# Expert outputs scattered by choice, batch and token instead of gathered back

**Profile.** How to read it: one execution, slowest core, us unless ns; L and a number is a source line. 1 busy time by engine, 2 the same in 40 slices (tenths; PEclk the granted TensorE clock), 3 DMA queues, 4 the chain that set the end, 5 groups by cost and what they waited for, 6 DMA issues and landing times.

```text
span 798.4 us, 12007 instructions
## 1 busy us (share of the span) xinstructions
PE 676.3 (85%) x4229; PEld 542.2 (68%) x4235; DVE 510.6 (64%) x1041; ACT 416.1 (52%) x779; POOL 249.6 (31%) x276
## 2 busy tenths in 40 slices
PE   0789999861899999999398999999999799799975
PEld 0588777651777777769296888978887387566542
DVE  3886677366565665625768777467775535677684
ACT  2604466444465565533228777468786532455543
POOL 2000642133132222107306747228373001122232
PEclk9988899775899999999599999999999999999997
DMA  8563943398667556569410133222368962111000
GB/s 249 207 231 110 328 122 85 106 387 310 226 204 249 166 170 192 170 223 291 127 31 5 58 83 76 62 49 62 93 195 222 367 229 74 53 54 40 14 14 30
DMA packets 80988, 119.09 MB, mean 149 GB/s; under 512 B 40649, under 2 KB 61053, under 8 KB 77345
## 3 DMA queue, kind: packets, MB, share of 16 engines
q1 hardware_dynamic: 77793, 109.80, 42.8%
q0 software_dynamic: 3136, 8.53, 4.2%
HBM read 97.24 MB, written 27.62 MB: 156 GB/s over the span
## 4 chain that ended last, share of the span: by engine, by line
PE 53%; issue 15%; DVE 12%; ACT 7%; POOL 5%; DMA 5%; ACTq 1%; SPq 0%; DVEq 0%; POOLq 0%
PE PS L148 12%; PE PS L150 11%; PE PS L149 11%; PE PS L1302 3%; PE PS L1363 3%; PE PS L1479 3%; POOL wraw L898 3%; PE PS L1664 3%; ACT w_hi L951 2%; DMA raw<-wkv_in 2%; DMA yg<-ys_scratch,slots 2%; PE PS L1687 1%; PE PS L1346 1%; DVE xt_lo L1720 1%; POOL yg L862 1%
## 5 line engine op out<-in xcount | busy, mean ns | idle before, releaser
L898 POOL TENSOR_TENSOR wraw<-wraw,rinv 128x361 f32<-128x361 f32 (+1 forms) x104 | 80.6, 788 | 104.8 <-DVE rinv L1883 104.0
L1726 DVE TENSOR_TENSOR w_lo<-w,w_hi 128x1408 fp32r<-128x1408 f32 x40 | 64.8, 1621 | 39.4 <-ACT w_hi L951 39.4
L1040 ACT ACTIVATE wraw<-PS,nmx 128x361 f32<-128x361 f32 (+1 forms) x104 | 58.6, 565 | 23.4 <-DVE nmx L1890 20.8
L1890 DVE TENSOR_REDUCE nmx<-PS 128x1 f32<-128x361 f32 (+1 forms) x104 | 54.5, 527 | 22.5 <-PE PS L150 22.0
L926 POOL TENSOR_TENSOR wraw<-gs,us 128x352 f32<-128x352 f32 (+1 forms) x28 | 26.7, 955 | 133.7 <-ACT gs L1217 106.4
L855 POOL DMA_INDIRECT xb<-xn_scratch,rows x20 | 35.0, 1751 | 103.2 <-PE PS L1274 100.1
L1893 DVE TENSOR_TENSOR pt_lo<-PS,pt_hi 128x384 fp32r<-128x384 f32 (+1 forms) x104 | 55.3, 532 | 14.3 <-ACT pt_hi L1046 13.3
L951 ACT CAST w_hi<-w 128x1408 fp32r x40 | 54.7, 1369 | 18.2 <-issue 9.9
L148 PE MATMUL PS<-w_hi,xt_hi 128*128 128x352 f32 x160 | 56.9, 356 | 6.0 <-DVE xt_lo L1720 5.8
L1479 PE MATMUL PS<-ident,wraw 128*128 128x128 f32 x312 | 51.9, 275 | 4.8 <-POOL wraw L898 2.8
L1302 PE MATMUL PS<-w,ht 128*128 128x512 f32 (+1 forms) x120 | 54.9, 593 | 0.6 <-DVE ht L1738 0.6
(11 more groups left out here) (274 smaller groups left out, 1854.8 us busy)
## 6 DMA issues: line engine op xcount, KB each, us to landing
w<-w_in SPq DMA_DIRECT2D x20, 768.0 KB, 5.7
w<-w_in SPq DMA_DIRECT2D x8, 1408.0 KB, 11.3
fq_raw<-foldq_in SPq DMA_DIRECT2D x6, 1088.0 KB, 8.1
cx_raw<-tile_scratch SPq DMA_DIRECT2D x6, 1024.0 KB, 5.1
ys_scratch<-yb SPq DMA_DIRECT2D x20, 256.0 KB, 5.7
ctx_scratch<-ctxo SPq DMA_DIRECT2D x24, 192.0 KB, 1.9
fp_raw<-foldp_in SPq DMA_DIRECT2D x6, 640.0 KB, 5.2
wraw<-wup_in SPq DMA_DIRECT2D x12, 256.0 KB, 4.3
```

Source lines behind the costliest of these rows:

```text
L898: pool.tensor_tensor(P1[slot][0:rows, 0:NK], P1[slot][0:rows, 0:NK], rinv[0:rows, jj, t:t + 1].broadcast_to((rows, NK)), ALU.mult).then_in ...
L1040: act.activation(P1[weights_slot(m, t)][r, 0:NK], PS[r, scores_bank(m, t), 0:NK], ACT.Exp, bias=nmx[r, jj, t:t + 1], accum_out=rsum[r, jj, ...
L1726: dve.tensor_tensor(WL[which][:, :], w12_of(dve_wlo.e, which), WH[which][:, :].bitcast(F32), ALU.subtract) \
L1890: dve.tensor_reduce(nmx[r, jj, t:t + 1], PS[r, scores_bank(m, t), 0:NK], AX.X, ALU.max, negate=True).then_inc(C["max"], 1)
```

**Timings so far.**

| | before |
|---|---|
| time, median of 3 runs | 793.67 us (793.0 to 801.0) |
| the profiled execution | 800.24 us, span 798.4 us |
| granted TensorE clock, mean | 0.936 |
| PE busy | 676.3 us (85%) |
| DVE busy | 510.6 us (64%) |
| ACT busy | 416.1 us (52%) |
| POOL busy | 249.6 us (31%) |
| DMA, mean over the span | 149 GB/s |
| chain: DMA `yg<-ys_scratch,slots` | 2% |

**Reference program.**

```python
def _L0_ffn_ref(x, Wg, W1, W2, W3):          # 8 experts, hidden width 352
    scores = jnp.einsum('btd,ed->bte', x, Wg)
    topk_s, topk_i = jax.lax.top_k(scores, 2)
    probs = jax.nn.softmax(topk_s, axis=-1)
    onehot = (topk_i[..., None] == jnp.arange(E)).astype(x.dtype)
    w = jnp.einsum('btk,btke->bte', probs, onehot)
    y = jnp.zeros_like(x)
    for e in range(E):
        h = silu(jnp.einsum('btd,hd->bth', x, W1[e])) * jnp.einsum('btd,hd->bth', x, W2[e])
        y = y + w[..., e:e + 1] * jnp.einsum('bth,dh->btd', h, W3[e])
    return y
...
x = x + _L0_xattn_ref(_layernorm(x), ctx, ...)
x = x + _L0_ffn_ref(_layernorm(x), ...)
x = x + _L1_xattn_ref(_layernorm(x), ctx, ...)   # queries of 16 heads from x, rotary keys from ctx
x = x + _L1_ffn_ref(_layernorm(x), ...)          # quantized
```

**Modification.** Outputs go by an indirect DMA of GpSimd to row (choice + 1) * 800 + batch * 100 + token of a larger `ys_scratch`; unused places go to row 0. The rows of a batch and choice then lie together, and SyncE loads them with plain DMAs. For this TensorE and VectorE compute one more table, `dest`. SyncE's list is put in another order: two fold weights, cosine and sine tables and the first keys' input, then (when all scatters have landed) the rows of batches 0 to 3, fold weights 5 to 7, the rows of batches 4 to 7. VectorE's list takes `weigh` of the first batches earlier between its fold steps, and those of batches 5 to 7 with the first queries; ScalarE takes the first square root one fold step earlier.

```diff
-        ys_scratch = nc.dram_tensor("ys_scratch", [NBLK * 128, D], F32, kind="Internal").ap()
+        ys_scratch = nc.dram_tensor("ys_scratch", [(TOPK + 1) * B * T, D], F32, kind="Internal").ap()
...
-            def store_block(i):
-                sp.wait_ge(E["yb"], i + 1)
-                sp.dma_start(ys_scratch[i * 128:(i + 1) * 128], YB[i % 2][:, :]).then_inc(E[f"ys{i % 2}"], 16)
-
-            sp.wait_ge(E["route"], 2)
+            sp.wait_ge(E["route"], 1)
...
                 load_block(i)
-                store_block(i - 2)
+
+            def load_foldq(k):
+                sp.dma_start(FQR[k][:, :, :], foldq_d[k]).then_inc(FOLDQ[k], 16)
+
+            def load_rows(b):
+                for k in range(TOPK):
+                    at = ((k + 1) * B + b) * T
+                    sp.dma_start(YG[TOPK * b + k][:, :], ys_scratch[at:at + T]).then_inc(YGS[b], 16)
+
             sp.wait_ge(E["ups"], NBLK)
-            for k in range(3, 5):
-                sp.dma_start(FQR[k][:, :, :], foldq_d[k]).then_inc(FOLDQ[k], 16)
-            store_block(NBLK - 2)
-            store_block(NBLK - 1)
-            for k in range(5, NP1):
-                sp.dma_start(FQR[k][:, :, :], foldq_d[k]).then_inc(FOLDQ[k], 16)
+            load_foldq(3)
+            load_foldq(4)
+            sp.wait_ge(E["yps"], NBLK)
             sp.dma_start(cosr[:, :, :], cos_d).then_inc(C["cs"], 16)
             sp.dma_start(sinr[:, :, :], sin_d).then_inc(C["cs"], 16)
...
             load_kv(0, 0)
             load_kv(1, 1)
+            for j in range(2):
+                sp.wait_ge(E[f"ys{j}"], 16 * NBLK // 2)
+            for b in range(B // 2):
+                load_rows(b)
+            for k in range(5, NP1):
+                load_foldq(k)
+            for b in range(B // 2, B):
+                load_rows(b)
...
+            pool.tensor_copy(tok_of[:, 0:B, 2 * NBLK:3 * NBLK], in_blk[:, 0:B, :]).then_inc(E["cast_pad"], 1)
+            pool.tensor_tensor(tok_of[:, B:KB_, 2 * NBLK:3 * NBLK], in_blk[:, B:KB_, :], in_blk[:, B:KB_, :], ALU.add).then_inc(E["cast_pad"], 1)
+
+            def store_block(i):
+                pool.wait_ge(E["yb"], i + 1)
+                if i > 0:
+                    pool.wait_ge(E[f"ys{(i - 1) % 2}"], 16 * ((i - 1) // 2 + 1))
+                pool.indirect_dma_start(ys_scratch, bass.IndirectOffsetOnAxis(ap=dest[:, i:i + 1], axis=0),
+                                        YB[i % 2][:, :], None).then_inc(E[f"ys{i % 2}"], 16)
...
                 pool.indirect_dma_start(XB[i % 2][:, :], None, xn_scratch,
                                         bass.IndirectOffsetOnAxis(ap=rows[:, i:i + 1], axis=0)).then_inc(XS[i % 2], 16)
-
-            for j in range(2):
-                pool.wait_ge(E[f"ys{j}"], 16 * NBLK // 2)
-            for b in range(B):
-                for k in range(TOPK):
-                    pool.indirect_dma_start(YG[TOPK * b + k][:, :], None, ys_scratch,
-                                            bass.IndirectOffsetOnAxis(ap=slots[:, k, b:b + 1], axis=0)).then_inc(YGS[b], 16)
+                if i == 4:
+                    pool.wait_ge(E["route"], 3)
+                if i >= 4:
+                    store_block(i - 4)
+            for i in range(NBLK - 4, NBLK):
+                store_block(i)
...
-                if i == NP1 - 2:
+                if i == NP1 - 3:
                     lnc_std(act, 0)
...
+            pe.wait_ge(E["cast_pad"], 7)
+            for kb in range(TOPK * B):
+                last = pe.matmul(PS[:, 0, 0:NBLK], at_pos[:, kb, :], tok_of[:, kb, 2 * NBLK:3 * NBLK],
+                                 start=(kb == 0), stop=(kb == TOPK * B - 1))
             last.then_inc(E["ranks"], 1)
...
+            dve.scalar_tensor_tensor(row_f[:, :], row_b[:, :], float(T), PS[:, 3, 0:NBLK], ALU.mult, ALU.add).then_inc(g, 1)
+            dve.wait_ge(g, 40)
+            dve.wait_ge(E["ranks"], 4)
+            dve.scalar_tensor_tensor(dest[:, :], PS[:, 0, 0:NBLK], float(B * T), row_f[:, :], ALU.mult, ALU.add) \
                 .then_inc(E["route"], 1)
...
             dve_fold(dve, 0, 0)
-            dve_fold(dve, 1, 1)
-            dve.wait_ge(C["krh"], 1)
-            dve.tensor_tensor(WKL[:, :, :], kr_raw[:, :, :], WKH[:, :, :].bitcast(F32), ALU.subtract).then_inc(C["krl"], 1)
-            dve_fold(dve, 2, 2)
...
             weigh(0)
+            dve_fold(dve, 1, 1)
+            weigh(1)
+            dve_fold(dve, 2, 2)
+            dve.wait_ge(C["krh"], 1)
+            dve.tensor_tensor(WKL[:, :, :], kr_raw[:, :, :], WKH[:, :, :].bitcast(F32), ALU.subtract).then_inc(C["krl"], 1)
+            weigh(2)
             dve_fold(dve, 3, 3)
-            weigh(1)
-            dve_fold(dve, 4, 0)
-            weigh(2)
             weigh(3)
             lnc_moments(dve, 0)
-            dve_fold(dve, 5, 1)
+            dve_fold(dve, 4, 0)
             lnc_rstd(dve, 0)
             normalise(dve, 2, 0)
             normalise(dve, 2, 1)
+            dve_fold(dve, 5, 1)
             weigh(4)
             dve_fold(dve, 6, 2)
-            weigh(5)
             dve_fold(dve, 7, 3)
...
-                if k < 2:
-                    weigh(6 + k)
-                if k == 1:
+                if k < 3:
+                    weigh(5 + k)
+                if k == 2:
                     lnc_moments(dve, 1)
-                if k == B // 2 - 2:
+                if k == B // 2 - 1:
                     lnc_rstd(dve, 1)
```

More of the change, by code:

```diff
@@ L168, in build_kernel @@
         probs = sb("probs", [T, 4, B])
-        slots = sb("slots", [T, TOPK, B], U32)
         blk_e = sb("blk_e", [1, NBLK], I32)
         rows = sb("rows", [128, NBLK], U32)
+        dest = nc.alloc_sbuf_tensor_at("dest", [128, NBLK], U32, offset=TABLE_AT)
         wg = [sb("wg_raw", [128, KC, NE])] + [sb(f"wg_{n}", [128, KC, NE], F32R) for n in ("hi", "lo")]
@@ L253, in build_kernel @@
         row_b = at("row_b", [128, NBLK], ROUTE_AT + 2304)
+        row_f = at("row_f", [128, NBLK], ROUTE_AT + 2432)
         at_pos = at("at_pos", [T, TOPK * B, 128], FQ_AT, BF16)
         in_blk = at("in_blk", [T, TOPK * B, NBLK], FQ_AT + 8 * D, BF16)
-        tok_of = at("tok_of", [T, TOPK * B, 2 * NBLK], FQ_AT + 8 * D + 2 * TOPK * B * NBLK, BF16)
+        tok_of = at("tok_of", [T, TOPK * B, 3 * NBLK], FQ_AT + 8 * D + 2 * TOPK * B * NBLK, BF16)
         PREP_AT = MOE_AT + 4 * D
@@ L392, in build_kernel @@
         XSTORED, XLOADED, MOVED, MOVED_LAST = A["x2"], A["x"], E["w12"], W["scst"]
-        YGS = [W[f"yg{i}"] for i in range(3)] + [E["xs0"], E["xs1"]] + [W[f"yg{i}"] for i in range(3, 6)]
-        YGS_FROM = [0] * 3 + [16 * NBLK // 2] * 2 + [0] * 3
+        YGS = [W[f"yg{i}"] for i in range(6)] + [W["lt0"], W["lt1"]]
         FOLDQ = [C["fq0"]] * 3 + [A["wctx"], A["wwkv"], A["wwq"], A["wwo"], E["consts"]]
@@ L598, in plain_tile @@
             return PLAIN[n // 2 % 2][:, a:a + w]
+        YGS_FROM = [0] * 6 + [16 * sum(len(parts(m, wraw)) for m in range(j, B + 1, 2) if m not in (2, 3)) for j in range(2)]
         OUTS = [sem("out_stored0"), sem("out_stored1")]
@@ L722, in load_foldp @@
                 sp.dma_start(FPR[i][:, :, :], foldp_d[i]).then_inc(O[f"fp{i % 4}"], 16)
-            for j in range(2):
-                sp.wait_ge(E[f"ys{j}"], 16 * NBLK // 2)
             def store_ctx(n, g):
@@ L844, in _ @@
                                    route[:, RT_BID:RT_BID + B, None].broadcast_to((T, B, NBLK)), ALU.mult).then_inc(E["cast_pad"], 1)
+            pool.tensor_copy(tok_of[:, 0:B, 2 * NBLK:3 * NBLK], in_blk[:, 0:B, :]).then_inc(E["cast_pad"], 1)
[6 more added lines that the diff above has]
+                                        YB[i % 2][:, :], None).then_inc(E[f"ys{i % 2}"], 16)
             pool.wait_ge(E["xnst"], 16 * B)
-            pool.wait_ge(E["route"], 3)
+            pool.wait_ge(E["route"], 2)
             pool.wait_ge(W["mul"], TURNED[B + 1])
@@ L1144, in _ @@
             act_sub(B)
-            act.wait_ge(E["route"], 2)
+            act.wait_ge(E["route"], 1)
             act.wait_ge(E["xnst"], 16 * B)
@@ L1289, in pe_htp @@
             if i == 0:
-                pe.wait_ge(E["cast_pad"], 7)
+                pe.wait_ge(E["cast_pad"], 9)
             wait(pe, E["h"], i + 1)
@@ L1588, in _ @@
                     pe.wait_ge(E["picked"], 3 + kb // 4)
-                last = pe.matmul(PS[:, 3, 0:2 * NBLK], at_pos[:, kb, :], tok_of[:, kb, :], start=(kb == 0), stop=(kb == TOPK * B - 1))
+                last = pe.matmul(PS[:, 3, 0:2 * NBLK], at_pos[:, kb, :], tok_of[:, kb, 0:2 * NBLK], start=(kb == 0), stop=(kb == TOPK * B - 1))
+            last.then_inc(E["ranks"], 1)
+            pe.wait_ge(E["cast_pad"], 7)
+            for kb in range(TOPK * B):
+                last = pe.matmul(PS[:, 0, 0:NBLK], at_pos[:, kb, :], tok_of[:, kb, 2 * NBLK:3 * NBLK],
+                                 start=(kb == 0), stop=(kb == TOPK * B - 1))
             last.then_inc(E["ranks"], 1)
             pe.wait_ge(E["w12"], 16 * NE)
-            pe.wait_ge(E["route"], 3)
```

(11 more changed lines are left out.)

**Predicted.** TensorE was taken to bound the kernel, running dry between experts and second attention. Queries 6.4 us earlier, against 1 us of routing and up to 1 us for later batches, perhaps some clock back: 5.5 us off, 788 us, range 777 to 800.

**Effect.** Slower: a run takes 1.2% more time than it did.

| | before | after |
|---|---|---|
| time, median | 796.01 us (6 runs, 793.0 to 801.0) | 808.01 us (6 runs, 804.11 to 808.81) |
| ratio, 95% interval | | 1.0121 (1.0092 to 1.015) |
| profiled execution | 800.24 us, span 798.4 us | 804.66 us, span 802.9 us |
| granted TensorE clock, mean | 0.936 | 0.924 |

The change makes the kernel slower by 1.2%, about 9.6 us by the ratio; the two medians lie 12.0 us apart. The two traces differ by 4.4 us only: the profiled execution of before lies near the top of its range of times, that of after near the bottom of its own.

What follows compares the result with a forecast made beforehand.

Steps and rivals of the forecast that it cites:

- The folds end about 3.5 us later, near 383.: Between experts and queries: three fold weights, 3.3 MB, load behind four batches' rows until 379, so folds end near 383.
- Queries 6.4 us earlier than before.: Second attention: with the sixteen gathers removed, transposes of batches 2 and 3 near 387.5, queries at 390 instead of 396.4.
- A shorter idle stretch of TensorE may win back some clock.: Between experts and second attention: TensorE idles for less time, which may win back some clock; no size given.
- The second half of the batches costs "up to 1 us".: Behind the first queries: the second half of the batches arrives later, a loss of up to 1 us.
- Removing the gathers brings rows earlier.: Behind the experts: eight plain loads, 1.6 MB at about 280 GB/s, bring four batches by 367; a gather landed at 380.8.
- The routing costs 1 us.: Ahead of the experts: the longer routing costs an estimated 1 us.
- Nothing was expected of the experts' loop.: Experts' loop: nineteen of the twenty scatters that replace stores run under the experts' matmuls; no gain or loss was counted.
- The strongest way to the other side: Scatters: 960 unused places write row 0, 13 us a block, last lands near 380, 808 us; slower by over 1%: 0.18.

Runs made afterwards that it cites:

- a second kernel: The changed kernel with fold weights 5 to 7 loaded right after the last expert matmul, ahead of the wait for the scatters and all rows; 798.38 us, ratio 1.0013.

**Why the prediction was wrong.**

The forecast was 788 us, 5.5 us off the 793.67 known then; measured were 808.01 us, 1.0121 times before. The main cause: loading three fold weights behind the scatters and behind eight row loads made TensorE wait 7.6 us for the weight of fold step 5, and in that wait its granted clock fell from 2.4 to 1.2 GHz. Steps 5 to 7 then took 21.6 us instead of 11.4. With nothing changed but sixty useless matmuls in that wait, the clock stayed up, these steps took 11.4 us and the kernel 799.87 us. With thirty of them, which left 2.2 us of the wait, the clock fell and the kernel took 805.23 us. With the three loads put ahead of the rows it took 798.38 us, though there another wait, of 2.3 us, was followed by the low clock. The second cause is separate: the new order in which VectorE weighs the last batches cost 5.1 us between the first and the fifth query.

- **"The folds end about 3.5 us later, near 383."** The step that failed. From the last expert output to the end of the folds the forecast had 28.6 us (383 - 354.4), against 24.9 before; measured were 43.0 (346.7 to 389.7). The 18.1 us more than before are 7.8 by which step 5 began later, 7.6 of them waiting, plus 10.2 of slow matmuls, but for a rounding. The larger error is the clock: the forecast let the steps behind the wait run at their old pace, a term put at nothing, and it measured 10.2 us. The smaller is the wait. The forecast went by the landing of the last weight and did not lay that of the first late weight beside the time at which step 5 wants it, 13.6 us behind the last output (368.0 - 354.4). By the forecast's own figures (rows there by 367, then 1.09 MB at 280 GB/s) this weight would land 16.5 us behind the last output, an estimate; it came after 21.4. Of these 4.9 us, 1.8 are the scatters': the last landed 7.9 us behind the last output and not 6.1, as each waits for the one before it.
- **Queries 6.4 us earlier than before.** With the folds late they began 6.8 us later, 52.8 us behind the last expert output against 46.0.
- **"A shorter idle stretch of TensorE may win back some clock."** The wrong way round. Before, the idle stretch of 7.0 us lay behind the folds, and the low clock fell on a stretch where TensorE was busy for 7.5 of 17.1 us. The change moved the wait ahead of 21.6 us of unbroken work, and the low clock lasted 37.5 us, 31.0 of them busy.
- **The second half of the batches costs "up to 1 us".** It cost 5.1 us between the first and the fifth query, and the cause wasn't the arrival of rows: with VectorE's order for these batches put back, and the loads left as changed, that stretch took 10.8 us instead of 15.7, and the kernel 800.79 us.
- **Removing the gathers brings rows earlier.** Right: the first batch was weighed 12 us behind the last expert output, before 16. This gain was real, and the wait that it removed (7.0 us ahead of the transposes) went too. But that wait was cheaper than the one that took its place.
- **The routing costs 1 us.** It can't be told from the spread: up to the first expert output the traces with the change need 213.9 to 216.8 us, those of before 216.3 and 217.2. From the router's probabilities to the first gather of tokens it is 11.9 to 12.4 us with the change, and 11.4 and 12.2 before.
- **Nothing was expected of the experts' loop.** It became 5.3 us shorter, 138.1 to 132.9. ScalarE's register read of the expert number no longer took up to a microsecond, and before, the blocks with a long read were the long ones (0.73 to 1.12 us of reading, 7.50 to 7.88 us a block, against 7.18 to 7.20 with a short one). What made the read long wasn't separated. Without this gain the change would have lost more.
- **The strongest way to the other side** was given as 808 us, by scatters of unused places to one row that take 13 us a block. The number was met by luck and not by this mechanism: scatters landed in 3.2 to 8.4 us.

With both moves together, fold weights first and the old order of the second half, the kernel took 793.46 us, ratio 0.9962 (0.9934 to 0.9989). So scatter and plain loads aren't slower than store and gather; the order of loads and of VectorE's list around them was. What is left open: of the 9.6 us of the ratio the stages of one pair of traces, at an equal first stage, show 6.8 (6.8 + 5.1 - 5.3 + 0.2). No trace explains the rest; executions of one kernel spread over 4.7 us (after) and 8.0 us (before) in the same runs.

Rows and fold weights got in each other's way in both orders. With the rows first, the weight of step 5 was issued behind them at 357.7 us and took 10.4 us to land, against 8.1 before. With the weights first, the first batch waited 11.19 us for its rows, and little of that was a place in line behind the weights: the rows were there 4.6 us after their issue, against 3.9 with the rows first. But they are issued only when the last scatter has landed, and that was 12.3 us behind the last output instead of 7.9. That the scatters were slowed by the weights under way with them is likely, but not shown apart.

The Trainium skill, page "DMA: Bandwidth & Descriptors", section "Two DMAs through the same engine are not ordered", says that descriptors within one queue of one DMA engine start in order. The trace of the changed kernel agrees: SyncE issued the rows of the first batch, the weight of step 5 and that of step 6 at 354.7, 357.7 and 358.1 us, and they landed in this order, by 358.5, 368.1 and 370.7 us.

**What to carry to other kernels.**

For each load in a queue write down when its reader wants it, and compare the first one that comes late; a sum of bytes over the whole stretch hides it. Price a new wait of TensorE by what it does next: a few idle microseconds ahead of a long unbroken run of matmuls can cost more at the lower clock than the wait itself, while the same idle time ahead of work that waits anyway costs less (here 7.5 us of work at the lower clock, against 31.0). An engine's list is ordered for one order of arrival; when the loads are moved, look at the list again.

**What the runs showed of the hardware.**

- An idle stretch of only 2.2 us was followed by 27.3 us at 1.2 GHz, from 1.5 us behind its end, though TensorE was busy for 20.26 of the 20.30 us behind it. In a second kernel the clock fell at the end of a wait of 2.27 us, for 23.9 us.
- At the low clock the clock did not come back while float32 matmuls of 64 columns followed each other without a gap for 21.6 us; with the same matmuls it stayed at 2.4 GHz for 24.8 us (363.0 to 387.8) where it had been there at their start.
- A scatter of 128 rows of 2 KB cost GpSimd 1.07 us (median) and landed after 5.6 us (median), about as fast as the plain stores that it replaced (median 5.7 us on the page of before), unused places at one row included.
- ScalarE's read of one number from SBUF into a register took between 0.28 and 1.12 us in the kernel before, and 0.27 to 0.30 after from the second block on.
